# Operand offsets of GpSimd products, a seven-way expert comparison, and another order of calls in a decoder layer on eight cores

## The edit

Three things are changed together. The table of which engine takes which product stays as it is.

1. *Offsets.* Many tiles are laid 2 floats (8 bytes) further, so that the two inputs of nearly every 512-wide POOL product, and of the 256-wide product of `hide`, lie 8 or 12 bytes apart modulo 16. Before, the tiles began at multiples of 16 bytes, and only `ekv` lay 4, 8, 12 or 0 bytes further, by its four (parity, half) slots, since a slot was 513 floats long.
2. *Ranking.* A score is compared with the seven others of its token instead of all eight, by one `is_gt` over a window that slides along the scores written twice; the second copy is the first times 1 - 2^-24, which settles ties. The subtraction, the comparison with `ties` and the constant `ties` go; a small multiplication comes in.
3. *Order.* Some 280 calls in the programs of the four compute engines stand elsewhere in their engine's order.

```diff
+SKEW = 2
+        def skewed(name, by, *shape):
+            size = math.prod(shape)
+            names = ("a", "b", "c", "d")[:len(shape)]
+            flat = sb(name, [P, by + size])[:, by:by + size]
+            return flat.rearrange(f"p ({' '.join(names)}) -> p {' '.join(names)}", **dict(zip(names, shape)))
-        x, apart = sb("x", [P, B, 3, T]), sb("apart", [P, T])
+        x, apart = sb("x", [P, B, 3 * T + 2 * SKEW]), sb("apart", [P, T])
-        mixed = sb("mixed", [P, PARITY, KVR, T])
-        ek_pad, ekv_pad = [sb(n, [P, PARITY, JT, 1 + T]) for n in ("ek", "ekv")]
+        mixed = skewed("mixed", SKEW, PARITY, KVR, T)
+        ek_pad, ekv_pad = sb("ek", [P, PARITY, JT, 1 + T]), sb("ekv", [P, PARITY, JT, SKEW + 2 + T])[:, :, :, SKEW:SKEW + 1 + T]
-        er, inv = [sb(n, [P, PARITY, JT, T]) for n in ("er", "inv")]
+        er, inv = skewed("er", SKEW, PARITY, JT, T), sb("inv", [P, PARITY, JT, T])
-        xek, xekv, xenk, xsb = [sb(n, [P, PARITY, JT, T]) for n in ("xek", "xekv", "xenk", "xsb")]
+        xek, xekv, xsb = [skewed(n, SKEW, PARITY, JT, T) for n in ("xek", "xekv", "xsb")]
+        xenk = sb("xenk", [P, PARITY, JT, T])
-        gated, hidden = sb("gated", [P, 2, OWN]), sb("hidden", [P, 2, OWN])
+        gated, hidden = skewed("gated", SKEW, 2, OWN), sb("hidden", [P, 2, OWN])
-        tm = sb("tm", [P, T])
+        tm = skewed("tm", SKEW, T)
...
             def scores(i):
                 tiles, _ = tiles_of(i)
                 dve.wait_ge(gexp_done, i + 1)
-                V.tensor_scalar(inverse_score[:, tiles, :], score[:, tiles, :], 1.0, 3e38, ALU.add, ALU.min)\
+                V.tensor_scalar(inverse_score[:, tiles, 0:E], score[:, tiles, :], 1.0, 3e38, ALU.add, ALU.min)\
                     .then_inc(choice, 1)
+                chose(i, 1)
+                V.tensor_scalar(inverse_score[:, tiles, E:2 * E], inverse_score[:, tiles, 0:E], BELOW, None, ALU.mult)\
+                    .then_inc(choice, 1)
 
             def compare(i):
-                chose(i, 1)
-                mine = inverse_score[:, tiles, :].rearrange("p n (e o) -> p n e o", o=1).broadcast_to([P, n, E, E])
-                others = inverse_score[:, tiles, :].rearrange("p n (o f) -> p n o f", o=1).broadcast_to([P, n, E, E])
-                V.tensor_tensor(beaten[:, tiles, :, :], mine, others, ALU.subtract).then_inc(choice, 1)
-                V.reciprocal(score[:, tiles, :], inverse_score[:, tiles, :]).then_inc(choice, 1)
+                chose(i, 2)
+                mine = inverse_score[:, tiles, 0:E].rearrange("p n (e o) -> p n e o", o=1).broadcast_to([P, n, E, E - 1])
+                first = inverse_score[:, tiles, 1:1 + E]
+                others = bass.AP(tensor=first.tensor, offset=first.offset,
+                                 ap=[list(first.ap[0]), list(first.ap[1]), [1, E], [1, E - 1]])
+                V.tensor_tensor(beaten[:, tiles, :, :], mine, others, ALU.is_gt).then_inc(choice, 1)
+                V.reciprocal(score[:, tiles, :], inverse_score[:, tiles, 0:E]).then_inc(choice, 1)
 
             def count_better(i):
-                chose(i, 2)
-                V.tensor_tensor(beaten[:, tiles, :, :].rearrange("p n e f -> p n (e f)"),
-                                beaten[:, tiles, :, :].rearrange("p n e f -> p n (e f)"),
-                                ties[:, :, :].rearrange("p e f -> p (e f)").rearrange("p (o q) -> p o q", o=1)
-                                .broadcast_to([P, n, E * E]), ALU.is_gt).then_inc(choice, 1)
-                chose(i, 4)
+                chose(i, 3)
                 V.tensor_reduce(rank[:, tiles, :], beaten[:, tiles, :, :], AX.X, ALU.add).then_inc(choice, 1)
...
     # the end of TensorE's program
             unit_down(7)
+            unit_down(8)
+            mask_sums(0)
+            unit_down(9)
+            mask_sums(1)
+            choice_sums(0)
+            choice_sums(1)
             fill(4, 59)
             fill(4, 52)
             shared_rows()
+            expert_rows()
             fill(4, 55)
-            unit_down(8)
             fill(4, 53)
-            mask_sums(0)
-            choice_sums(0)
-            mask_sums(1)
-            unit_down(9)
-            choice_sums(1)
             fill(4, 47)
             fill(4, 56)
-            expert_rows()
...
     # the end of VectorE's program
             logits(1)
+            gate_hidden(9)
+            add_weights(0)
+            scores(1)
             own_choice()
-            scores(1)
             compare(1)
             count_better(1)
-            gate_hidden(9)
             choose(1)
-            add_weights(0)
             count_chosen(1)
             weigh(1)
             add_weights(1)
```

More of the change, by code:

```diff
@@ L4 @@
+import math
 from contextlib import ExitStack
@@ L163, in build @@
             "mask_step", "combined", "f_norm", "f_rstd_done", "final")]
-        N_POOL_CONSTS = 8
+        N_POOL_CONSTS = 6
+        BELOW = 1.0 - 2.0 ** -24
         def at(b, j):
@@ L428, in _ @@
             part(1)
+            check(0, 0)
             mix(1, 0)
-            check(0, 0)
+            part(2)
+            mix(1, 2)
             estimate(0, 0)
-            mix(1, 2)
-            part(2)
+            mix(1, 1)
             newton(0, 0)
-            mix(1, 1)
             part(3)
+            check(1, 0)
             mix(2, 0)
@@ L440, in _ @@
             scale_and_shift(0)
-            mix(3, 0)
-            check(1, 0)
             estimate(1, 0)
             newton(1, 0)
+            mix(3, 0)
+            mix(3, 2)
+            estimate(1, 1)
             check(1, 1)
-            estimate(1, 1)
             cross_value(0, 0)
             cross_boost(0, 0)
+            cross_in(0, 1)
             cross_value(0, 1)
             cross_residual(0, 0)
-            cross_in(0, 1)
             scale_and_shift(1)
@@ L454, in _ @@
             cross_residual(0, 1)
-            mix(3, 2)
+            mix(3, 1)
+            check(2, 0)
+            cross_in(1, 0)
             estimate(2, 0)
-            mix(3, 1)
+            cross_in(1, 1)
+            own_scale_and_shift()
             estimate(2, 1)
-            check(2, 0)
-            own_scale_and_shift()
-            cross_in(1, 0)
             newton(2, 0)
+            check(3, 0)
             cross_value(1, 0)
-            check(3, 0)
-            cross_in(1, 1)
             cross_timed(1, 0)
@@ L469, in _ @@
             cross_residual(1, 0)
+            estimate(3, 1)
             hide(0)
-            estimate(3, 1)
             hide(1)
@@ L692, in _ @@
             exp_r(0, 0)
-            scale_shifted(1, 0)
             log(0, 0)
@@ L696, in _ @@
             exp_k(0, 1)
+            scale_shifted(1, 0)
+            refine(0, 0)
+            exp_r(0, 1)
             scale_shifted(1, 2)
-            exp_r(0, 1)
-            refine(0, 0)
             log(0, 1)
             inverse(0, 1)
+            scale_shifted(1, 1)
             exp_k(1, 0)
-            exp_r(1, 0)
-            scale_shifted(1, 1)
             scale_shifted(2, 0)
             scale_shifted(2, 2)
+            exp_r(1, 0)
+            log(1, 0)
             scale_shifted(2, 1)
+            inverse(1, 0)
+            scale_shifted(3, 0)
+            exp_k(1, 1)
             row_sums(0)
@@ L710, in _ @@
             square_rows(0)
[L711 to L714, removed]
+            scale_shifted(3, 2)
             exp_r(1, 1)
+            refine(1, 0)
             normalise(0)
+            exp_k(2, 0)
             log(1, 1)
-            refine(1, 0)
+            exp_minus_x1(0, 0)
+            exp_r(2, 0)
             inverse(1, 1)
-            exp_k(2, 0)
-            exp_minus_x1(0, 0)
             exp_x1(0, 0)
+            exp_x1(0, 1)
+            copy_x1(0, 0)
+            copy_x1(0, 1)
             exp_minus_x1(0, 1)
-            copy_x1(0, 0)
-            exp_x1(0, 1)
-            copy_x1(0, 1)
             seed(1)
-            scale_shifted(3, 2)
-            exp_r(2, 0)
+            log(2, 0)
+            exp_r(2, 1)
+            exp_k(2, 1)
+            inverse(2, 0)
             scale_shifted(3, 1)
             row_sums(1)
-            log(2, 0)
             negate_mean(1)
             square_rows(1)
-            inverse(2, 0)
-            exp_k(2, 1)
-            exp_r(2, 1)
+            log(2, 1)
+            inverse(2, 1)
+            exp_k(3, 0)
+            normalise(1)
+            exp_r(3, 0)
             square(0, 0)
-            normalise(1)
-            log(2, 1)
-            exp_k(3, 0)
             exp_minus_x1(1, 0)
+            scale_own()
+            exp_x1(1, 0)
             copy_x1(1, 0)
             copy_x1(1, 1)
[L745 to L748, removed]
             exp_x1(1, 1)
+            own_moments()
             exp_minus_x1(1, 1)
-            own_moments()
             refine(2, 0)
@@ L767, in _ @@
             tanh(0)
+            refine(3, 0)
             inverse(3, 1)
-            refine(3, 0)
             normalise(2)
+            copy_sums(0)
+            copy_up(1)
```

(117 more changed lines are left out.)

65 lines of the change are left out of this document (29 added, 36 removed).

## The program it belongs to

```python
# x, ctx: (4, 512, 256) f32
xx = q_shift_1d(x)                      # a quarter of the channels one token back, a quarter one token on
k, v, r = [(x * mix + xx * (1 - mix)) @ W.T for mix, W in ((mk, Wk), (mv, Wv), (mr, Wr))]
# WKV, over time: out = (a + e^(u+k) v) / (b + e^(u+k)); a = a e^w + e^k v; b = b e^w + e^k
x = layernorm(x + (sigmoid(r) * wkv(k, v)) @ Wo.T)
# cross, over time: out = A + e^(u+x) (ctx Bm + max(t-1, 0)); A = e^-w A + [t>0] e^x ctx; Bm = e^w Bm + [t>0] e^-x
x = layernorm(x + cross(x, ctx))
scores = sigmoid(x @ gate_w.T + bias)   # 8 experts
topw, topi = top_k(scores, 2)           # of equal scores the lower index wins
topw /= topw.sum(-1) + 1e-8
for e in range(8):                      # wmean: mean of topw over ALL tokens that chose e
    out += where(chosen(e), mlp_e(x) * wmean(e), 0)
x = layernorm(x + out + shared_mlp(x))
```

## Baseline

| | before |
|---|---|
| device time, median of 3 | 137.42 us (136.21 to 137.57) |
| span of the profiled execution, slowest core | 131.8 us (other cores from 129.4) |
| PE matmul busy | 116.0 us (88%), 526 instructions |
| DVE busy | 110.9 us (84%), 197 |
| ACT busy | 87.5 us (66%), 226 |
| POOL busy | 84.9 us (64%), 91 |
| chain that ended last | PE 35%, DVE 17%, ACT 15%, issue 12%, POOL 12%, DMA 4% |

### Its profile

The page is one execution under the profiler, slowest core; times in us unless marked ns, Lnnn a source line. Parts: engine busy times, 40 slices in busy tenths (PEclk is TensorE's granted clock), DMA queues, the critical chain, the costliest instruction groups (busy, mean ns, idle before and its releaser), DMA issues.

```text
span 131.8 us, 1863 instructions; the slowest of 8 cores (129.4 to 131.8 us)
## 1 busy us (share of the span) xinstructions
PE 116.0 (88%) x526; PEld 76.1 (58%) x526; DVE 110.9 (84%) x197; ACT 87.5 (66%) x226; POOL 84.9 (64%) x91
## 2 busy tenths in 40 slices
PE   7899999999999999799589998999999866939960
PEld 7854444854452754334147787787687644728850
DVE  1548969807999999999999999999999999994962
ACT  3103935886999599899799989959998423421400
POOL 7203795498759399998789299565787884310621
PEclk9999888888899998899999999999999999995599
DMA  3899999999500401300000320000000000000002
GB/s 85 240 238 290 320 295 362 339 344 320 207 0 0 159 2 20 139 0 0 0 0 0 73 91 2 0 0 0 5 2 0 0 0 5 0 0 0 0 0 80
DMA packets 5145, 11.93 MB, mean 90 GB/s; under 512 B 1168, under 2 KB 2448, under 8 KB 4752
## 3 DMA queue, kind: packets, MB, share of 16 engines
q1 hardware_dynamic: 4848, 11.68, 28.3%
q10 hardware_dynamic: 288, 0.14, 0.4%
HBM read 11.55 MB, written 0.26 MB: 90 GB/s over the span
## 4 chain that ended last, share of the span: by engine, by line
PE 35%; DVE 17%; ACT 15%; issue 12%; POOL 12%; DMA 4%; POOLq 1%; SPq 0%; ACTq 0%; DVEq 0%
PE bank L849 11%; PE bank L847 10%; PE bank L877 8%; DMA x<-x_turned 4%; PE bank L979 3%; POOL rstd L367 3%; ACT x L570 3%; ACT x L582 2%; ACT x L591 2%; POOL xek L403 2%; POOL mixed L344 2%; DVE xek L1239 2%; ACT bank L626 1%; DVE total L1411 1%; PE bank L964 1%
## 5 line engine op out<-in xcount | busy, mean ns | idle before, releaser
L849 PE MATMUL bank<-mixed,wk 128*128 128x512 f32 x48 | 26.8, 642 | 0.4 <-POOL mixed L344 0.4
L847 PE MATMUL bank<-x,wk 128*128 128x512 f32 x48 | 26.7, 640 | 0.0
L964 PE MATMUL bank<-x_turned,gu 128*128 128x256 f32 x80 | 19.0, 383 | 0.9 <-DVE gated L1254 0.8
L849 PEld LDWEIGHTS bank<-mixed,wk 128*128 128x128 f32 x48 | 9.7, 203 | 13.5 <-issue 11.5
L964 PEld LDWEIGHTS bank<-x_turned,gu 128*128 128x128 f32 x80 | 14.9, 191 | 3.7 <-DVE gated L1254 1.2
L877 PE MATMUL bank<-wo,ekv 128*128 128x256 f32 x64 | 15.7, 400 | 0.6 <-ACT bank L626 0.5
L877 PEld LDWEIGHTS bank<-wo,ekv 128*128 128x128 f32 x64 | 12.4, 198 | 5.2 <-ACT bank L626 2.7
L344 POOL TENSOR_TENSOR mixed<-mixed,x 128x512 f32<-128x512 f32 x9 | 11.4, 1274 | 5.2 <-ACT mixed L542 5.2
L847 PEld LDWEIGHTS bank<-x,wk 128*128 128x128 f32 x48 | 9.3, 204 | 8.8 <-issue 8.6
L979 PE MATMUL bank<-dn,hidden 128*128 128x256 f32 x40 | 11.9, 422 | 1.4 <-ACT inv L688 1.2
L1130 DVE TENSOR_TENSOR_SCAN bank<-bank,ek 128x512 f32<-128x512 f32 x8 | 9.8, 1225 | 3.2 <-ACT ek L522 3.1
(11 more groups left out here) (160 smaller groups left out, 267.8 us busy)
## 6 DMA issues: line engine op xcount, KB each, us to landing
x<-x_turned SPq DMA_DIRECT2D x11, 256.0 KB, 7.3
gu<-gate_up SPq DMA_DIRECT2D x1, 2560.0 KB, 17.8
ctx<-ctx_turned SPq DMA_DIRECT2D x4, 512.0 KB, 6.1
rows<-x_rows SPq DMA_DIRECT2D x3, 512.0 KB, 7.3
dn<-down SPq DMA_DIRECT2D x1, 1280.0 KB, 20.6
wk<-w_kvr SPq DMA_DIRECT2D x5, 128.0 KB, 5.6
wo<-w_o SPq DMA_DIRECT2D x1, 256.0 KB, 8.0
out<-total SPq DMA_DIRECT2D x2, 128.0 KB, 1.7
```

What stands on the lines that cost most here:

```text
L847: pe.matmul(bank[:, :], wk[:, m, j, 1, :], x_in(b, 2), start=True, stop=False)
L849: pe.matmul(bank[:, :], wk[:, m, j, 0, :], mixed[:, b % PARITY, m, :], start=False, stop=True)\
L964: last = pe.matmul(kvr_banks[u % 2][:, g * OWN:(g + 1) * OWN], gu[:, k, u, g, :], x2_turned[:, k, :], start=g == 0 and k == 0, stop=k == J ...
```

## Forecast, written ahead of the run

The prediction took VectorE to bound the kernel from about 40 to 120 us, then a serial tail. Offsets 0.5, ranking 1.2 and order at the end 1.5 made 3.2 us off 137.42, so 134.2 us, range 132.0 to 136.3.

## Timing with the edit

The edit saved 1.2% of the run time.

| | before | after |
|---|---|---|
| device time, median of 4 | 136.82 us (136.21 to 137.57) | 135.40 us (133.99 to 135.67) |
| ratio to before, 95% interval | | 0.9879 (0.9829 to 0.9928) |
| span of the profiled execution, slowest core | 131.8 us | 132.2 us |
| PE busy | 116.0 us (88%) | 125.1 us (95%) |
| POOL busy | 84.9 us (64%) | 75.1 us (57%) |

The kernel is 1.2% faster, 1.4 us where 3.2 were forecast. The two profiled executions do not stand at one clock. In every later execution for which both are on record, the device time is 1.7 to 1.9 us above the span of the slowest core. By that the profiled execution before (131.8 us) is an estimated 133.6 us, quicker than all four timed ones (136.21 us and more), and the cores of the kernel before that took 133 us or more in later runs stood at 0.81 to 0.83.

A forecast was written before the change was run, and what follows sets the result against it.

The forecast's parts named there:

- VectorE bounds the kernel from 40 to 120 us: Middle of the kernel: VectorE is the bound, busy for 77.76 of 80 us; a serial tail follows.
- Offsets, counted at 0.5 us: GpSimd products: about 8 us less GpSimd time, closing only VectorE's waits; 0.5 us, new order in the middle included.
- the strongest way to the other side: GpSimd products 8 bytes apart really cost 1.51 us, GpSimd falls behind VectorE, about 140 us; slower by over 1%: 0.08.
- Ranking, counted at 1.2 us: VectorE's critical path: second comparison goes, two operations shrink by an eighth, a 0.1 us multiplication comes per round; about 1.2 us.
- Order at the end, counted at 1.5 us: Kernel's end: gate first, last down projection runs under the ranking, the factors' 1.52 us wait goes; 1.5 us gained.

## Review

### Why the prediction was right in direction and gained less than it said

The prediction said 134.2 us, 3.2 us less than 137.42, within 132.0 to 136.3. Measured were 135.40 us beside 136.82, so 1.4 us less (ratio 0.9879, interval 0.9829 to 0.9928), and 135.61 beside 136.83 on another chip. The direction and the range held; the gain was less than half of what was counted, and it did not come from where it was counted. That the sum still fell within the range is partly luck: the offsets gave 1.2 us more than their term, the ranking and the order together at least 2 us less.

**The main cause.** The offsets bring the gain. Put alone into the kernel before, they gave 1.7 us (131.15 against 132.87, ratio 0.9863, interval 0.9798 to 0.9929); taken out of the changed kernel, they left nothing of the gain (136.77 against 136.12; cores at full clock 128.05 against 128.1). With the ranking added in the old order the gain was 2.4 us (130.44, ratio 0.9786, interval 0.9716 to 0.9857). The new order adds nothing to that on the cores that set the time: at 0.82 of the clock the whole change stands 1.75 us below the kernel before (132.45 against 134.2 us per core), and offsets and ranking without the new order 2.1 us (131.7 against 133.8, on another chip). These two ran on different chips. On one chip, and with the new offsets in both, the new order with the old ranking took 132.8 us on such cores and the old order with the new ranking 131.7: 1.1 us, of which the ranking explains some 0.7. That the order costs the remaining 0.4 us is not clear of noise; that it does not give 1.5 is shown.

**"VectorE bounds the kernel from 40 to 120 us": the step that failed.** It was read off one core's profile, whose clock was back at 1.00 from 60 us on, in an execution quicker than those that were timed. With TensorE at 0.81 it does not hold, whatever the order: with offsets and ranking new and the old order, a core at 0.81 had TensorE busy for 98.0 of the 100 us from 20 to 120 and VectorE for 74.05 of the 80 us from 40 to 120, where a core at full clock in the same execution had VectorE busy for 76.86. The changed kernel at 0.81 shows the same, 97.2 and 73.29 us. There TensorE is the bound. Two findings show that this takes the order's gain. With offsets and order new and the old ranking, cores at full clock took 125.05 us and cores at 0.82 took 132.8, a loss of 7.75 us, against 5.7 for the kernel before and 5.8 with the old order. And with one of the two matmuls of each projection left out of both kernels the change was worth 5.5 us (130.32 against 135.84) instead of 1.2; that this is more than the 3.2 us forecast is not explained.
**Offsets, counted at 0.5 us: undersized.** That 8 bytes apart costs about what 12 does was right (1.09 us for both), and so the strongest way to the other side, products of 1.51 us, did not come. The one slow product was held up by VectorE: laid 12 bytes apart, it still took 1.47 us beside the same VectorE operation. GpSimd's busy time fell by 9.8 us, where 8 were counted. But its price was put only into VectorE's waits. VectorE's own operations were held up by GpSimd's products, and shorter products hold them for less: its busy time was 110.6 to 111.2 us on the cores of the kernel before and 109.5 to 109.8 with the offsets alone. At the same clock of 0.93 to 0.94 that is about 1.1 us less, beside a gain of 1.7; where the rest comes from is not traced. By the Trainium skill, page "SBUF — State Buffer", section "SBUF: two separate sides", the port pair that VectorE and GpSimd share is an exclusive lock: whichever of two conflicting instructions starts first has it to its end, and the other waits. The trace agrees: a VectorE multiplication of 0.21 us took 1.08 when it started 0.07 us after a GpSimd product, and ended 0.06 us after that product did.

**Ranking, counted at 1.2 us: oversized.** Its terms as written even add up to 1.4: 1.26 us for the comparison that goes, 0.34 for an eighth of the two beside it, less 0.2 for the multiplications. It gave 0.7 us in the old order (131.15 to 130.44), where the multiplications took 0.39 us together and the first comparison, beside a GpSimd product, 1.28 us instead of 0.85. In the new order it gave some 0.3 to 0.5, by runs on different chips (135.19 us without it, 0.9 below before, against 1.2 to 1.4 for the whole). There the added multiplication fell beside GpSimd products and took 1.08 and 0.50 us instead of 0.21 and 0.18. In the new order the comparison and the sum did shrink as counted, from 0.96 and 0.95 us to 0.85 and 0.84.

**Order at the end, counted at 1.5 us: not gained.** The wait of the factors behind the last down projection went, as forecast. But the first ranking now stands behind a scan and a sum (its comparison began at 111.78 us instead of 110.00), the last unit's gate came at 116.87 us, only 0.6 earlier, and the factors at 121.33 instead of 121.66. Taking one wait off the end was counted as if everything ahead of it and behind it stayed in place, while some 280 other calls were moved.

What stands behind the factors did not stay in place either. Both orders ran on one chip with the new offsets (the new order with the old ranking). At full clock the factors came some 2 us earlier in the new order, more than was forecast, but the stretch from them to the end grew: 10.9 to 11.7 us instead of 9.4 to 10.0. At 0.81 they came about 0.5 us earlier, and that stretch took 10.9 to 11.9 us instead of 9.7 to 9.9, on average 1.5 more. In sum that is the 1.0 to 1.1 us by which the new order was slower there. In the new order TensorE's clock fell to the lower level around the factors on all eight cores. That this lengthens the tail is seen within one execution of the whole change: three cores had the fall and needed 10.9 us behind the factors, five had not and needed 9.6 to 9.7. The old order had such falls too, on one core of eight there and on three on another chip, but 9.4 to 10.0 us behind the factors all the same.

### What to carry to other kernels

Look at the granted clock of every core before naming the bound, and whether the profiled execution is as slow as the timed ones: a kernel whose TensorE is 88% busy near full clock may be bound by it at 0.81, and an order that is better at one clock need not be at the other. When GpSimd and VectorE both work on SBUF, count a faster GpSimd product also in VectorE's own durations, and keep small VectorE operations of a critical chain away from it. When waits at the end are moved, look at TensorE's clock behind them too. A reordering is a change of its own, and its gain can't be read from the one wait that it removes.

### What the runs showed of the hardware

- A GpSimd product of two f32 tiles of 128 x 512 that VectorE does not hold up takes 1.09 us where the inputs start 8 or 12 bytes apart modulo 16 (first minus second), and 1.27 us at 0 or 4; of 128 x 256 0.64 us (8 bytes apart) and 0.73 us (0 bytes apart). By the Trainium skill, page "GPSIMD Engine Reference", section "Elementwise — side-by-side cycle accounting", two inputs cost 2.6 cycles an element; at the 1.2 GHz of the same page that is an estimate of 1.11 us for 512, near the quicker of the two.
- Cores of one execution ran at different clocks, in pairs: 0.83 on cores 0, 1, 6 and 7 and 0.99 on cores 2 to 5, with spans of 131.1 to 132.5 and 124.7 to 126.5 us. Which pairs it was changed from execution to execution; on one chip all cores of both full kernels stood at 0.81 to 0.83, on another at 0.91 to 0.95.
- On a core at 0.81, the clock was 0.52, near the lower level, after 4.26 us of dependent two-column matmuls, and the next matmuls took almost twice their time.
- In the changed kernel TensorE's clock fell from 0.81 to the lower level near the end on three of eight cores and not on the other five, and the stretch behind the factors took 10.9 us instead of 9.6 to 9.7.
